# Attention with decayed scores: a wide constant product ahead of each tile's transposes, and the output copy moved from ScalarE to VectorE

## The chip, the core and the metric

The kernel runs on one core of a Trainium2 chip. A core has five engines that run side by side, each through its own list of instructions in order: TensorE (PE in the profile; its weight loads are PEld), VectorE (DVE), ScalarE (ACT), GpSimd (POOL) and SyncE (SP, which issues transfers here). They meet through semaphores only. TensorE writes to PSUM, eight banks of 512 float32 columns on 128 partitions. The metric is the device time of one execution in microseconds (us), the median of several runs.

## The reference, cut to what matters

The program computes three layers in turn on 16 batches of 1024 rows of 64 numbers: a token mixer, an attention with decayed scores, and a routed feed-forward layer. The change touches the attention alone. For each batch and each of 8 heads of 8 channels it computes:

```python
scores = jnp.einsum('bhqd,bhkd->bhqk', q, k) / jnp.sqrt(jnp.float32(dk))
mask = jnp.tril(jnp.ones((s, s), bool))
p_ = jax.nn.softmax(jnp.where(mask, scores, -1e+32), axis=-1) * mask
distcum = jnp.cumsum(p_, axis=-1)
disttotal = p_.sum(-1, keepdims=True)
dist = jnp.sqrt(jnp.clip((disttotal - distcum) * pos, 0.0))   # pos: |i - j|
total_effect = jnp.clip(jnp.exp(dist * gamma), 1e-05, 100000.0)
scores = jnp.where(mask, scores * total_effect, -1e+32)
p = jax.nn.softmax(scores, axis=-1)
out = jnp.einsum('bhqk,bhkd->bhqd', p, v)
```

So each head has two softmaxes with a running sum between them, over a lower triangle of 1024 x 1024.

## The kernel before, in words

`attention_phase` works through 64 groups (NSTEP = 16 batches x 4 pairs of heads). A group has 16 units: two heads, and for each the eight blocks of 128 query rows in the order 7, 0, 6, 1, 5, 2, 4, 3, so wide units (1024, 896, 768, 640 keys) and narrow ones (128 to 512 keys) take turns. Units with an even number are the wide ones. A unit's keys are cut into tiles of up to 512, its second softmax being worked on by tiles: 24 tiles in a group (NT), 1536 in all.

The work is a software pipeline that is written out by hand. In each step `s` an engine does one stage for each of several units; the delay of a stage (MAX, EXP, SCAN and so on, lines 42 to 46) says how many steps behind the newest unit it works. Four groups are one body of a loop, which runs 15 times. What each engine does in a step, in this order:

- TensorE (`pe_step`): scores for the second softmax into `s2` (`pe_back`, lines 594 and 595), after VectorE has read the ones before it; then for each tile of the unit 12 steps back `pe_transposes`: up to four transposes of 128 columns into the bank `tp` (line 646), after ScalarE has emptied that bank, and after them the value products of the tile two before (`pe_values`, line 619), which are collected in the bank `op` for four units; every fourth step `pe_rows` (line 632), which turns the collected products `ot` back into rows; last the scores of the newest unit into `s1` (`pe_front`), after VectorE's scan has freed that buffer.
- ScalarE (`act_step`): the exponential of each transposed tile from `tp` to `pt` (line 684); every fourth step the copy of `op`, 128 x 512, to `ot` in SBUF (line 689); and then the exponentials and logarithms of lines 694 to 708.
- VectorE (`dve_step`): multiply `xe` by `s2` with a running maximum (line 720); every fourth step a copy of 36 columns of `tp` to `o` (line 730, after `pe_rows`); the maximum over a unit's scores `s1` (line 735); the running sum, called the scan (line 744); and two small instructions.
- GpSimd (`pool_step`): three passes over `xe` (lines 759, 765, 770).

`identb` is a 128 x 128 identity in bf16 that the kernel holds from its start. The lines that the change moves or stands beside:

```python
                for i in range(n):
                    last = pe.transpose(tp[k % 2][:, i * P:(i + 1) * P], span(m, u, (j0 + i) * P, (j0 + i + 1) * P), ident[:])
...
                m, u = at(i, c, s, OUT)
                if m and u % 4 == 3:
                    act.wait_ge(sem("products"), m.n * NT + tiles_of(u)[-1] + 1)
                    act.copy(ot[u // 4 % 2][:], op[:]).then_inc(sem("ot"), 1)
```

Of the kernel before, what the change touches and what calls it, by code (L numbers as in the profile page):

```python
# [14 lines left out]
P = 128  # L15
# [22 lines left out]
NT = len(TILES)  # L38
# [7 lines left out]
OUT, ROWS, KEEP = 14, 14, 15  # L46
# [18 lines left out]
def first(m):  # L65
    return isinstance(m.n, int) and m.n == 0
# [6 lines left out]
def tiles_of(u):  # L73
    return [k for k, tile in enumerate(TILES) if tile[0] == u]
# [439 lines left out]
def attention_phase(nc, a, st, hold):  # L514
# [4 lines left out]
    ident, identb, maskb, pos, par, fold = (hold[n] for n in ("ident", "identb", "maskb", "pos", "par", "fold"))  # L519
    with ExitStack() as c:  # L520
# [3 lines left out]
        def sem(n):  # L524
            if n not in names:
                names[n] = c.enter_context(nc.semaphore("b_" + n))
            return names[n]
# [9 lines left out]
        ot = [sb(f"ot{i}", [P, 512]) for i in range(2)]  # L537
# [4 lines left out]
        tp = [c.enter_context(nc.psum_tensor(f"tp{i}", [P, 512], F32)) for i in range(2)]  # L542
        op = c.enter_context(nc.psum_tensor("op", [P, 512], F32))

        def group(i, c):


            if isinstance(i, int) and not 0 <= PER * i + c < NSTEP:
                return None
            return Group(i * PER + c, c % 2, i * (PER // 2) + c // 2, c % HP)  # L550

        def at(i, c, s, delay):

            d, u = divmod(s - delay, NU)
            return group(i, c + d), u

        def span(m, u, k0=0, k1=None):

            lo = START[u] + 1
            return xe[m.p][:, lo + k0:lo + (WIDTH[u] if k1 is None else k1)]  # L560
# [13 lines left out]
        def whole(m, u):  # L574

            return xe[m.p][:, START[u]:START[u] + WIDTH[u] + 1]
# [31 lines left out]
        def pe_values(pe, m, k):  # L608

            u, j0, n = TILES[k]  # L610
            g, qb = UNITS[u]
            pe.wait_ge(sem("exp2"), m.n * NT + k + 1)
            if k == 0:
                pe.wait_ge(sem(f"v_loaded{m.p}"), m.turn * 16 + 16)
            if j0 == 0 and u % 4 == 0 and (u > 0 or not first(m)):
                pe.wait_ge(sem("ot"), m.n * NQ + u // 4)
            for i in range(n):
                j = j0 + i
                last = pe.matmul(op[32 * i:32 * i + VW, (u % 4) * P:(u % 4 + 1) * P],  # L619
                                 vals[m.p][:, j, g * VW:(g + 1) * VW], pt[k % NPT][:, i * P:(i + 1) * P],  # L620
                                 start=j0 == 0, stop=j + 4 > qb)
            last.then_inc(sem("products"), 1)
# [13 lines left out]
        def pe_transposes(pe, m, before, u):  # L636

            pe.wait_ge(sem("shifted"), m.n * NU + u + 1)
            if u % 4 == 2 and (u > 2 or not first(m)):
                pe.wait_ge(sem("o"), m.n * NQ + u // 4)  # L640
            for k in tiles_of(u):
                _, j0, n = TILES[k]
                if not first(m) or k > 1:
                    pe.wait_ge(sem("exp2"), m.n * NT + k - 1)
                for i in range(n):
                    last = pe.transpose(tp[k % 2][:, i * P:(i + 1) * P], span(m, u, (j0 + i) * P, (j0 + i + 1) * P), ident[:])  # L646
                last.then_inc(sem("transposed"), 1)
                if k >= TILES_BEHIND:
                    pe_values(pe, m, k - TILES_BEHIND)
                elif before is not None:  # L650
                    pe_values(pe, before, k - TILES_BEHIND + NT)
# [22 lines left out]
        def act_step(act, i, c):  # L674
            for s in range(NU):
                m, u = at(i, c, s, EXP2)
                if m:

                    for k in tiles_of(u):
                        n = TILES[k][2]  # L680
                        act.wait_ge(sem("transposed"), m.n * NT + k + 1)
                        if not first(m) or k >= NPT:
                            act.wait_ge(sem("products"), m.n * NT + k - NPT + 1)
                        act.activation(pt[k % NPT][:, 0:n * P], tp[k % 2][:, 0:n * P], ACT.Exp, scale=-1.0).then_inc(sem("exp2"), 1)  # L684
                m, u = at(i, c, s, OUT)
                if m and u % 4 == 3:

                    act.wait_ge(sem("products"), m.n * NT + tiles_of(u)[-1] + 1)
                    act.copy(ot[u // 4 % 2][:], op[:]).then_inc(sem("ot"), 1)  # L689
                m, u = at(i, c, s, ROOT)  # L690
                if m and u % 2 == 0:

                    act.wait_ge(sem("log"), m.n * NU + u + 2)
                    act.activation(two(m, u), two(m, u), ACT.Exp, scale=0.5).then_inc(sem("root"), 1)  # L694
                m, u = at(i, c, s, EFFECT)
                if m and u % 2 == 0:
                    act.wait_ge(sem("root"), m.n * (NU // 2) + u // 2 + 1)
                    act.activation(two(m, u), two(m, u), ACT.Exp, scale=rate(m, u)).then_inc(sem("effect"), 1)  # L698
                m, u = at(i, c, s, LOG)
                if m and u % 2 == 0:  # L700
                    for v in (u, u + 1):
                        act.wait_ge(sem("clipped"), m.n * NU + v + 1)
                        act.activation(whole(m, v), whole(m, v), ACT.Ln, scale=rtot[:, m.p, v:v + 1], bias=tiny[:, 0:1]).then_inc(sem("log"), 1)  # L703
                m, u = at(i, c, s, EXP)
                if m:

                    act.wait_ge(sem("negmax"), m.n * NU + u + 1)
                    act.activation(s1[u % 2][:, 0:WIDTH[u]], s1[u % 2][:, 0:WIDTH[u]], ACT.Exp,  # L708
                                   bias=negmax[:, m.p, u:u + 1]).then_inc(sem("exp1"), 1)


        def dve_step(dve, i, c):
            for s in range(NU):
                m, u = at(i, c, s, WEIGH)
                if m:

                    dve.wait_ge(sem("effect"), m.n * (NU // 2) + u // 2 + 1)
                    dve.wait_ge(sem("scores2"), m.n * NU + u + 1)
                    alone(dve, sem)
                    dve.tensor_tensor_reduce(out=span(m, u), in0=span(m, u), in1=s2[:, 0:WIDTH[u]], scale=1.0, scalar=-3.4e38,  # L720
                                             op0=ALU.mult, op1=ALU.max, accum_out=max2[:, m.p, u:u + 1]).then_inc(sem("weighted"), 1)
                m, u = at(i, c, s, KEEP)
                if m and u % 4 == 3:

                    q = u // 4
                    dve.wait_ge(sem("rows"), m.n * NQ + q + 1)
                    if q == 0:
                        dve.wait_ge(sem("o_stored"), m.n * 16 + 1)
                    pairs = o[:, UNITS[u][0], :].rearrange("p (a w) -> p a w", a=4)
                    dve.tensor_copy(pairs[:, 0:4:3, :] if q % 2 == 0 else pairs[:, 1:3, :],  # L730
                                    tp[rows_bank(q)][:, 0:4 * VW].rearrange("p (a w) -> p a w", a=2)).then_inc(sem("o"), 1)
                m, u = at(i, c, s, MAX)
                if m:
                    dve.wait_ge(sem("scores1"), m.n * NU + u + 1)
                    dve.tensor_reduce(negmax[:, m.p, u:u + 1], s1[u % 2][:, 0:WIDTH[u]], AX.X, ALU.max,  # L735
                                      negate=True).then_inc(sem("negmax"), 1)
                m, u = at(i, c, s, SCAN)
                if m:

                    old, _ = at(i, c, s, SCAN + 2 * NU)  # L740
                    if old:
                        dve.wait_ge(sem("transposed"), old.n * NT + tiles_of(u)[-1] + 1)
                    dve.wait_ge(sem("exp1"), m.n * NU + u + 1)
                    dve.tensor_tensor_scan(behind(m, u)[:, ::-1], s1[u % 2][:, 0:WIDTH[u]][:, ::-1],  # L744
                                           zero[:, 0:1].to_broadcast([P, WIDTH[u]]), 0.0, ALU.add, ALU.add).then_inc(sem("scan"), 1)
                    if u % 2 == 1:
                        dve.wait_ge(sem("scan"), m.n * NU + u + 1)
                        dve.reciprocal(rtot[:, m.p, u - 1:u + 1], totals(m, u - 1))
                        dve.tensor_scalar(most[:, m.p, u - 1:u + 1], totals(m, u - 1), limit(m, u), None, ALU.mult).then_inc(sem("rtot"), 1)  # L749
# [556 lines left out]
```

## Time and profile before

| what | value |
|---|---|
| median of 3 runs | 4298.01 us (4287.84 to 4309.74) |
| the profiled execution's own time | 4301.38 us |
| its span, first to last instruction | 4299.3 us |
| mean granted clock of TensorE | 0.845 of full |
| busy over the span: PE, DVE, ACT, POOL | 3461.0, 3515.4, 3530.6, 2894.8 us |

The table's last line is a mean over three phases. Up to about 600 us the token phase runs, from about 3930 us the last layer; between them lies the attention with about 62 of its 64 groups, and it is this stretch that has to be read for the change. "Idle before" in the rows below is the time in which the engine stood still just ahead of instructions of that kind, and after the arrow stands what ended most of it. The granted clock is 1.00 at 2.4 GHz and 0.50 at 1.2 GHz; values between are a stretch that has some of both.

### The profile page before, as it was taken

The page shows a single profiled execution, that of the slowest core. Times are in us where ns is not written, and L with a number is a line of the kernel's source. Part 1 is how long each engine was busy: PE and PEld are TensorE (multiplying, and loading weights), DVE is VectorE, ACT ScalarE, POOL GpSimd, SP SyncE. Part 2 cuts the span into 40 slices and gives each one's busy share as a digit, 9 for nine tenths or more (in the row PEclk, how much of TensorE's full clock was granted, in tenths as well). Part 3 has the DMA queues.
Part 4 walks back from the last instruction along what each step waited for, and adds up shares of the span by engine and source line. Part 5 has one row for each costly group of instructions (what it writes and reads, how often), then busy time and mean ns, then how long its engine had stood idle before and what let it go on. Part 6 is the DMA issues. An engine that isn't in the chain of part 4 may idle for free. (4 is left out here: it accounts for less than half of the span.)

```text
span 4299.3 us, 85756 instructions
## 1 busy us (share of the span) xinstructions
PE 3461.0 (81%) x24768; PEld 1715.5 (40%) x24768; DVE 3515.4 (82%) x6167; ACT 3530.6 (82%) x5175; POOL 2894.8 (67%) x3124
## 2 busy tenths in 40 slices
PE   6888758878787878888878787878787878888798
PEld 2333224444444434444444443444444444444443
DVE  5676678888888988888888888888898888888476
ACT  1222269999999999999999999999999999999444
POOL 0101168888787888887878788878787878888100
PEclk9999968888888888887778888887788878888899
DMA  2222200000000000000000000000000000000121
GB/s 95 62 59 62 52 27 16 15 16 15 16 15 16 15 16 15 16 15 16 15 16 15 16 15 16 15 16 15 16 15 16 15 16 15 16 15 9 35 53 35
DMA packets 90057, 102.65 MB, mean 24 GB/s; under 512 B 25792, under 2 KB 58944, under 8 KB 89024
## 3 DMA queue, kind: packets, MB, share of 16 engines
q1 hardware_dynamic: 89536, 96.64, 8.1%
q8 instruction: 212, 3.47, 0.3%
q14 instruction: 309, 2.53, 0.2%
HBM read 66.20 MB, written 30.41 MB: 22 GB/s over the span
## 5 line engine op out<-in xcount | busy, mean ns | idle before, releaser
L770 POOL TENSOR_TENSOR xe<-xe,pos 128x1024 f32<-128x1024 f32 (+7 forms) x1024 | 1348.7, 1317 | 167.4 <-DVE xe L744 156.5
L744 DVE TENSOR_TENSOR_SCAN xe<-s,zero 128x1024 f32<-128x1024 f32 (+7 forms) x1024 | 1378.5, 1346 | 12.4 <-ACT s L708 10.8
L594 PE MATMUL s<-ks,qs 96*128 96x512 bf16 (+3 forms) x3072 | 965.1, 385 | 505.9 <-DVE max L720 301.0
L646 PE MATMUL tp<-ident,xe 128*128 128x128 f32 x4608 | 996.9, 336 | 112.2 <-ACT pt L684 103.0
L765 POOL TENSOR_SCALAR xe<-xe,most 128x1024 f32<-128x1024 f32 (+7 forms) x1024 | 759.7, 742 | 398.4 <-DVE most L749 397.5
L735 DVE TENSOR_REDUCE negmax<-s 128x1 f32<-128x1024 f32 (+7 forms) x1024 | 771.4, 753 | 245.4 <-PE s L595 236.7
L708 ACT ACTIVATE s<-s,negmax 128x1024 f32<-128x1024 f32 (+7 forms) x1024 | 787.8, 769 | 127.3 <-DVE negmax L735 126.8
L703 ACT ACTIVATE xe<-xe,tiny,rtot 128x1025 f32<-128x1025 f32 (+7 forms) x1024 | 862.2, 927 | 0.0
L720 DVE CUSTOM_DVE_ANT_0 xe<-xe,s 128x1024 f32<-128x1024 f32 (+7 forms) x1024 | 754.7, 737 | 88.6 <-issue 82.2
L759 POOL TENSOR_SCALAR xe<-xe,max 128x1024 f32<-128x1024 f32 (+7 forms) x1024 | 764.6, 747 | 72.5 <-DVE max L720 72.4
L684 ACT ACTIVATE pt<-tp 128x512 f32<-128x512 f32 (+3 forms) x1536 | 763.6, 552 | 46.2 <-PE tp L646 25.2
L619 PE MATMUL op<-pt,vals 128*9 128x128 f32 x9216 | 719.8, 314 | 75.1 <-ACT ot L689 74.1
L646 PEld LDWEIGHTS tp<-ident,xe 128*128 128x128 f32 x4608 | 615.4, 169 | 412.1 <-issue 195.7
L698 ACT ACTIVATE xe<-xe,par 128x1154 f32<-128x1154 f32 x512 | 677.6, 1323 | 0.0
L594 PEld LDWEIGHTS s<-ks,qs 96*128 96x128 bf16 x3072 | 259.8, 111 | 974.9 <-DVE max L720 500.2
L694 ACT ACTIVATE xe<-xe 128x1154 f32<-128x1154 f32 x512 | 635.7, 1242 | 0.0
L595 PE MATMUL s<-maskb,identb 128*128 128x128 bf16 x2048 | 498.7, 247 | 0.0
L619 PEld LDWEIGHTS op<-pt,vals 128*9 128x9 f32 x9216 | 177.0, 90 | 413.5 <-issue 254.8
L632 PEld LDWEIGHTS tp<-fold,ot 128*128 128x128 f32 x2048 | 277.3, 210 | 61.2 <-issue 60.3
L632 PE MATMUL tp<-fold,ot 128*128 128x9 f32 x2048 | 301.0, 275 | 0.7 <-ACT ot L689 0.7
L595 PEld LDWEIGHTS s<-maskb,identb 128*128 128x128 bf16 x2048 | 225.3, 110 | 173.6 <-issue 92.7
L223 POOL TENSOR_TENSOR rest<-qk,part 128x1024 f32<-128x1024 f32 x16 | 34.1, 2129 | 326.4 <-DVE part L271 326.4
(140 smaller groups left out, 2456.5 us busy)
## 6 DMA issues: line engine op xcount, KB each, us to landing
qs<-qk_parts SPq DMA_DIRECT2D x384, 48.0 KB
ks<-qk_parts SPq DMA_DIRECT2D x384, 48.0 KB
qk_parts<-part SPq DMA_DIRECT2D x96, 128.0 KB, 2.2
xT<-in_xT SPq DMA_DIRECT2D x32, 256.0 KB, 3.7
value_rows<-va SPq DMA_DIRECT2D x64, 72.0 KB, 1.6
vals<-value_rows SPq DMA_DIRECT2D x64, 72.0 KB, 1.8
attended_rows<-o SPq DMA_DIRECT2D x64, 72.0 KB, 1.6
os<-attended_rows SPq DMA_DIRECT2D x16, 288.0 KB, 2.9
```

The lines of the kernel that those rows point to most:

```text
L594: pe.matmul(dst[:, lo:hi], q, ks[m.p][g][:, lo:hi], start=True, stop=hi < w)
L619: last = pe.matmul(op[32 * i:32 * i + VW, (u % 4) * P:(u % 4 + 1) * P], vals[m.p][:, j, g * VW:(g + 1) * VW], pt[k % NPT][:, i * P:(i + 1) ...
L646: last = pe.transpose(tp[k % 2][:, i * P:(i + 1) * P], span(m, u, (j0 + i) * P, (j0 + i + 1) * P), ident[:])
L684: act.activation(pt[k % NPT][:, 0:n * P], tp[k % 2][:, 0:n * P], ACT.Exp, scale=-1.0).then_inc(sem("exp2"), 1)
L703: act.activation(whole(m, v), whole(m, v), ACT.Ln, scale=rtot[:, m.p, v:v + 1], bias=tiny[:, 0:1]).then_inc(sem("log"), 1)
L708: act.activation(s1[u % 2][:, 0:WIDTH[u]], s1[u % 2][:, 0:WIDTH[u]], ACT.Exp, bias=negmax[:, m.p, u:u + 1]).then_inc(sem("exp1"), 1)
L720: dve.tensor_tensor_reduce(out=span(m, u), in0=span(m, u), in1=s2[:, 0:WIDTH[u]], scale=1.0, scalar=-3.4e38, op0=ALU.mult, op1=ALU.max, ac ...
L735: dve.tensor_reduce(negmax[:, m.p, u:u + 1], s1[u % 2][:, 0:WIDTH[u]], AX.X, ALU.max, negate=True).then_inc(sem("negmax"), 1)
L744: dve.tensor_tensor_scan(behind(m, u)[:, ::-1], s1[u % 2][:, 0:WIDTH[u]][:, ::-1], zero[:, 0:1].to_broadcast([P, WIDTH[u]]), 0.0, ALU.add, ...
L759: pool.tensor_scalar(span(m, u), span(m, u), -1.0, max2[:, m.p, u:u + 1], ALU.mult, ALU.add).then_inc(sem("shifted"), 1)
L765: pool.tensor_scalar(span(m, u), span(m, u), most[:, m.p, u:u + 1], 0.0, ALU.min, ALU.max).then_inc(sem("clipped"), 1)
L770: pool.tensor_tensor(span(m, u), span(m, u), pos[:, T - WIDTH[u]:T], ALU.mult).then_inc(sem("far"), 1)
```

## The change: what it does

Two edits, both in the attention. In `pe_transposes`, after the wait for the free bank and ahead of a tile's transposes, one matrix product of the identity with four copies of itself (bf16, 512 columns) fills the whole bank `tp`. The transposes then write over it; its columns that no transpose covers are not read. And the copy of `op` to `ot` goes from ScalarE, after the tiles' exponentials, to VectorE, after the weighting pass (`WEIGH`) and ahead of `KEEP` and `MAX`. Some line numbers shift in the changed kernel: the new product is line 645 there, the transposes 647, the weighting pass 716, the new copy 722, the maximum 736.

```diff
--- before.py
+++ after.py
@@ -642,6 +642,7 @@
                 _, j0, n = TILES[k]
                 if not first(m) or k > 1:
                     pe.wait_ge(sem("exp2"), m.n * NT + k - 1)
+                pe.matmul(tp[k % 2][:].rearrange("p (a b) -> p a b", a=4), identb[:], identb[:].unsqueeze(1).to_broadcast([P, 4, P]), start=True, stop=True)
                 for i in range(n):
                     last = pe.transpose(tp[k % 2][:, i * P:(i + 1) * P], span(m, u, (j0 + i) * P, (j0 + i + 1) * P), ident[:])
                 last.then_inc(sem("transposed"), 1)
@@ -682,11 +683,6 @@
                         if not first(m) or k >= NPT:
                             act.wait_ge(sem("products"), m.n * NT + k - NPT + 1)
                         act.activation(pt[k % NPT][:, 0:n * P], tp[k % 2][:, 0:n * P], ACT.Exp, scale=-1.0).then_inc(sem("exp2"), 1)
-                m, u = at(i, c, s, OUT)
-                if m and u % 4 == 3:
-
-                    act.wait_ge(sem("products"), m.n * NT + tiles_of(u)[-1] + 1)
-                    act.copy(ot[u // 4 % 2][:], op[:]).then_inc(sem("ot"), 1)
                 m, u = at(i, c, s, ROOT)
                 if m and u % 2 == 0:
 
@@ -719,6 +715,11 @@
                     alone(dve, sem)
                     dve.tensor_tensor_reduce(out=span(m, u), in0=span(m, u), in1=s2[:, 0:WIDTH[u]], scale=1.0, scalar=-3.4e38,
                                              op0=ALU.mult, op1=ALU.max, accum_out=max2[:, m.p, u:u + 1]).then_inc(sem("weighted"), 1)
+                m, u = at(i, c, s, OUT)
+                if m and u % 4 == 3:
+
+                    dve.wait_ge(sem("products"), m.n * NT + tiles_of(u)[-1] + 1)
+                    dve.tensor_copy(ot[u // 4 % 2][:], op[:]).then_inc(sem("ot"), 1)
                 m, u = at(i, c, s, KEEP)
                 if m and u % 4 == 3:
 
```

On VectorE, just inside the loop's body, before the change; s_0 and s_1 are the two buffers of the first scores, and the 128x1 reduction of s_0 is that of a wide unit:

```order
L744 SCALAR_TENSOR_TENSOR xe<-s_0,zero 128x640 [waits b_exp1,b_transposed]
L717 REGISTER_ALU
L718 REGISTER_ALU [waits b_effect]
L720 ISA xe,max<-xe,s 128x640 [waits b_scores2]
L720 ISA max 128x1
L734 ISA
L735 TENSOR_REDUCE negmax<-s_0 128x1 [waits b_scores1]
```

The same place after it:

```order
L716 ISA xe,max<-xe,s 128x640 [waits b_scores2]
L716 ISA max 128x1
L721 ISA
L722 COPY ot<-op 128x512 [waits b_products]
L735 ISA
L736 TENSOR_REDUCE negmax<-s_0 128x1 [waits b_scores1]
```

The copy stands between the weighting pass of a wide unit and the reduction of the next wide one (1024 or 768 columns).

On TensorE, one step with two tiles before (s1_0 is a buffer of the first scores, tp0 and tp1 the two tile banks, pt1 and pt2 two of the three buffers of exponentials):

```order
L646 MATMUL tp1<-ident,xe0 128x128 [waits b_exp2,b_o,b_shifted]
L646 MATMUL tp1<-ident,xe0 128x128 x3
L619 MATMUL op<-pt1,vals0 9x128 [waits b_exp2]
L619 MATMUL op<-pt1,vals0 9x128 x3
L646 MATMUL tp0<-ident,xe0 128x128 [waits b_exp2]
L646 MATMUL tp0<-ident,xe0 128x128 x2
L619 MATMUL op<-pt2,vals0 9x128 [waits b_exp2]
L594 MATMUL s1_0<-ks10,qs10 128x512 [waits b_scan]
```

The same step after:

```order
L645 MATMUL tp1<-identb 128x512 [waits b_exp2,b_o,b_shifted]
L647 MATMUL tp1<-ident,xe0 128x128 x4
L619 MATMUL op<-pt1,vals0 9x128 [waits b_exp2]
L619 MATMUL op<-pt1,vals0 9x128 x3
L645 MATMUL tp0<-identb 128x512 [waits b_exp2]
L647 MATMUL tp0<-ident,xe0 128x128 x3
L619 MATMUL op<-pt2,vals0 9x128 [waits b_exp2]
L594 MATMUL s1_0<-ks10,qs10 128x512 [waits b_scan]
```

The new product takes over the wait for the free bank that the first transpose had, and one stands before every tile. Two of them lie between the second scores and the first scores of a wide unit.

## Rows read from the trace of the kernel before

**Rows 1.** The page, part 2: granted clock in 40 slices.
```profile
PEclk9999968888888888887778888887788878888899
```

**Rows 2.** Windows, core 0: length, busy time (instructions) per engine, clock, DMA share, GB/s.
```profile
600.00:3930.00 3330.00, 2694.45 (x20422) 1392.16 (x20418) 2887.14 (x5229) 3188.55 (x4731) 2743.96 (x2987) 0.82 0.05 15
```

**Rows 3.** Lines, 600 to 3930 us: count, busy us, mean ns, idle before, releasers.
```profile
L689 ACT COPY ot<-op 128x512 f32<-128x512 f32 x249 | 159.4, 640 | 1.1
L708 ACT ACTIVATE s<-s,negmax 128x640 f32<-128x640 f32 x996 | 767.3, 770 | 99.0 <-DVE negmax L735 98.6
L735 DVE TENSOR_REDUCE negmax<-s 128x1 f32<-128x512 f32 x996 | 750.6, 754 | 227.3 <-PE s L595 218.8
L730 DVE COPY o<-tp 128x36 f32<-128x36 f32 x249 | 48.1, 193 | 109.0 <-PE tp L632 107.3
L720 DVE CUSTOM_DVE_ANT_0 xe<-xe,s 128x384 f32<-128x384 f32 x996 | 734.2, 737 | 79.0 <-issue 78.1
L594 PE MATMUL s<-ks,qs 96*128 96x512 bf16 (+3 forms) x2988 | 935.6, 384 | 452.8 <-DVE max L720 296.1 <-DVE xe L744 135.1
L646 PE MATMUL tp<-ident,xe 128*128 128x128 f32 x4482 | 970.0, 336 | 109.6 <-ACT pt L684 101.0 <-POOL xe L759 7.4
L619 PE MATMUL op<-pt,vals 128*9 128x128 f32 x8968 | 701.1, 314 | 73.2 <-ACT ot L689 72.3
```

**Rows 4.** Timeline, 1131 us: the loop's turn (start, length, idle before in brackets).
```profile
1131.03 0.56 DVE L720 CUSTOM_DVE_ANT_0 xe<-xe,s 128x384 f32<-128x384 f32 x1 [5.97 <-issue]
```

**Rows 5.** Timeline, 1376 to 1381 us: around one copy of op.
```profile
1375.82 1.22 DVE L735 TENSOR_REDUCE negmax<-s 128x1 f32<-128x1024 f32 x1
...
1377.47 0.55 PE L646 MATMUL tp<-ident,xe 128*128 128x128 f32 x3 [1.07 <-ACT pt L684]
1377.49 0.68 ACT L689 COPY ot<-op 128x512 f32<-128x512 f32 x1
...
1378.22 0.41 PE L619 MATMUL op<-pt,vals 128*9 128x128 f32 x8 [0.20 <-ACT ot L689]
...
1380.24 0.19 DVE L730 COPY o<-tp 128x36 f32<-128x36 f32 x1 [1.08 <-PE tp L632]
```

**Rows 6.** Lines by form, 600 to 3930 us: three widths of the maximum.
```profile
L735 DVE TENSOR_REDUCE negmax<-s 128x1 f32<-128x1024 f32 x125 | 153.0, 1224 | 54.8 <-PE s L595 52.0
L735 DVE TENSOR_REDUCE negmax<-s 128x1 f32<-128x768 f32 x124 | 118.2, 954 | 68.8 <-PE s L595 67.6
L735 DVE TENSOR_REDUCE negmax<-s 128x1 f32<-128x512 f32 x125 | 85.5, 684 | 1.6 <-PE s L595 1.3
```

**Rows 7.** Timeline of PE at full clock (1361 to 1372 us).
```profile
1361.54 0.60 PE L646 MATMUL tp<-ident,xe 128*128 128x128 f32 x4
...
1372.13 0.39 PE L594 MATMUL s<-ks,qs 96*128 96x512 bf16 x1
1372.36 0.22 PE L595 MATMUL s<-maskb,identb 128*128 128x128 bf16 x1
```

**Rows 8.** Timeline of PE at half clock (1380 to 1385 us).
```profile
1380.12 0.31 PE L595 MATMUL s<-maskb,identb 128*128 128x128 bf16 x1
1380.22 0.63 PE L594 MATMUL s<-ks,qs 96*128 96x512 bf16 x1
...
1384.70 1.06 PE L646 MATMUL tp<-ident,xe 128*128 128x128 f32 x4
```

**Rows 9.** Windows at full clock, at half clock, and the token phase; columns as in rows 2.
```profile
1360.00:1366.00 6.00, 4.10 (x37) 1.97 (x37) 5.93 (x13) 6.00 (x10) 5.64 (x7) 1.00 0.00 0
1380.20:1384.80 4.60, 4.60 (x27) 2.21 (x25) 3.87 (x6) 4.60 (x9) 3.71 (x4) 0.50 0.16 51
0.00:300.00 300.00, 244.84 (x1124) 88.03 (x1124) 189.85 (x207) 71.20 (x82) 26.11 (x20) 0.98 0.26 72
```

## The prediction

> **What bounds the kernel now.** I first read the page's row of the granted clock [rows 1]: about nine tenths in the first slices and the last, seven or eight tenths in most of those between, so the attention is the phase in which TensorE is slowed, and it fills the stretch from 600 to 3930 us. The change is in that phase alone, so I took the busy times of that stretch by themselves [rows 2]: of 3330 us ScalarE is busy 3188.6 (96%), VectorE 2887.1 (87%), TensorE 2694.5 (81%). The reader is to see that ScalarE has 141 us of idle time left, VectorE 443 and TensorE 636. ScalarE is the tightest, by a margin that the mean over the whole span (82% for three engines alike) does not show.
>
> Then I read who waits for whom [rows 3]. VectorE's idle time is 218.8 us ahead of the maximum, for first scores from TensorE, 107.3 us ahead of the small copy, for the turned rows from TensorE, and 78.1 us of "issue". The last is not a wait for an engine: one of them, of 5.97 us, is in [rows 4], at the turn of the loop, and 14 turns of some 5.6 us make the 78. The change leaves these as they are; the loop's body gets 96 more products on TensorE and 16 copies go from one engine's body to another's, which I cost at nothing there. TensorE in turn waits 173 us for ScalarE (101.0 for an emptied tile bank, 72.3 for the copy `ot`) and 431 us for VectorE. ScalarE waits 98.6 us for VectorE, some of it behind the turns of the loop.
>
> So the three form a ring, and a wait put down to TensorE can have its root in ScalarE. [rows 5] show one such case: TensorE stands still 1.07 us because ScalarE has not emptied the tile bank, then 0.20 us for the copy, and as a result the small copy on VectorE waits 1.08 us for the turned rows. That is why I take ScalarE for the bound and much of VectorE's idle time for its echo.
>
> **The copy that leaves ScalarE.** There are 256 in the program (64 groups of 4), 249 of them in this stretch: 159.4 us of ScalarE's time [rows 3]. ScalarE falls to 3029 us busy. If it stayed the bound, the stretch would shorten by as much. I take 150 us, since some of the echo cannot vanish (ends: 100, were a third of VectorE's waits TensorE's own, and 159).
>
> **The copy that arrives on VectorE.** No row shows a 128x512 copy out of PSUM there. The nearest are the maximum over 512 columns, 684 ns [rows 6], which also reads PSUM, and the copy of 36 columns, 193 ns [rows 3]; ends 0.45 and 0.69 us, I take 0.65, nearer to the row of the same width. 249 x 0.65 = 162 us. It stands just ahead of the maximum of a 1024 or a 768 unit, and there VectorE now waits 52.0 + 67.6 = 119.6 us for scores [rows 6]. A wait there covers the copy. As the echo of ScalarE shrinks these waits too, I count half, 60 us. Net on VectorE +102 us (ends: 249 x 0.45 - 60 = +52, and 249 x 0.69 with no cover = +172). Its own wait is for value products that TensorE gives out a step earlier, so I cost it at nothing; were TensorE late, the maximum behind it would wait anyway. Behind it are queued the maximum, the scan and the small copy. TensorE gets `ot` earlier than from ScalarE, which stands in the 150.
>
> **The wide products.** One per tile, 1536 in all. At full clock a 512-column product of bf16 takes 0.39 us and a 128-column one 0.22 [rows 7]; that is 0.44 ns per column, and as work behind work 512 columns cost 0.23 us. At half clock it is 0.63 and 0.31 [rows 8], so 0.43 us. Its weights are the same identity each time and load while other work runs. It stands behind the wait for the bank, so it cannot fill that wait, and it delays the transposes. In full stretches TensorE has room: in the one of [rows 9] it is busy 4.10 of 6.00 us while VectorE is busy 5.93, so there I let nothing through. In half stretches it has none: 4.60 of 4.60 us busy, VectorE 3.87. If half clock is left for 20% of the time (next part), 307 products of 0.43 us are 131 us, of which I let 75 reach the path, as some fall where VectorE is not waiting. Ends: nothing, and half of all product time, 205 us (1229 x 0.23 + 307 x 0.43 = 415).
>
> **The clock.** The stretch has 0.82 [rows 2], which is full clock for 64% of it and half for 36%. The token phase has 0.98 with TensorE busy 82% [rows 9], no more than here (81%). So busy time alone does not keep the clock up; what differs is that the attention's busy time is latency and small pieces, with short stops. A wide product streams 512 columns without one, 24 times in a group of some 53 us. I take a clock of 0.90, the middle between 0.82 and 0.98; half clock then holds for 20% of the time. In the half-clock stretch of [rows 9] VectorE is busy 84% of the time, in the full-clock one 99%. So moving 16% of the stretch from one to the other gives 0.15 x 0.16 x 3330 = 80 us (ends: nothing, and 0.15 x 0.36 x 3330 = 180 for a clock of 1.00).
>
> **The sum.** -150 + 102 + 75 - 80 = -53 us. Against the profiled execution's own time of 4301.4 us this is 4248; that execution lies 3 us above the median of the runs shown, so I say 4245 us, 1.2% faster. VectorE would then be the tightest: 2887 + 162 = 3049 us busy in a stretch of 3277, with ScalarE at 3029.
>
> **Rival A, slower: TensorE becomes the late one.** The clock stays at 0.82, because the low stretches come from the waits and the turns of rows between. Then 0.36 x 1536 x 0.43 + 0.64 x 1536 x 0.23 = 464 us are added and TensorE is busy 3158 of 3330 us. The place is the step with two tiles: both products lie between the second scores and the first scores of the wide unit, and VectorE's maximum waits for those. It decides once more than about a quarter of the products' time gets through; with a quarter, 116 us, and no gain of the clock, the sum is -150 + 102 + 116 = +68: 4366 us. For it speaks that TensorE has no idle time at all in the half-clock stretch [rows 9]. Against it speak the 431 us in which it waits for VectorE [rows 3].
>
> **Rival B, no change: VectorE takes ScalarE's place.** Its work of 3049 us, the 78 of the loop's turns, the 107 for turned rows (which need TensorE's own work) and half of the 219 for scores make 3344 us against 3330: 4312 us. For it speaks that its waits are only partly an echo; against it the case of [rows 5].
>
> **Rival C, much faster: the clock stays at full.** Then -150 + 102 + 0 - 180 = -228, which ScalarE's 3029 us and its stops of about 100 us cut to -200: 4098 us. For it speaks the token phase's 0.98. Against it speak the stops at the loop's turns and at the rows, which the products do not fill. The Trainium skill (TensorE: Matmul & The Clock Gate, Part 4: PE-mode transpose) says that transposes do not count as activity for the clock; by that rule more than a third of this phase's TensorE time counts for nothing now, and a bf16 product ahead of each would be what was missing. The trace goes part of the way with it: the attention, which has the transposes, has the lower clock, yet the full-clock stretch of [rows 9] has them too.
>
> **Chances.** The forecast 0.50, A 0.22, B 0.20, C 0.08. This measurement can hardly tell a change under 0.5% (21 us) from none. The forecast's own range is 4195 to 4300. Faster than by 0.5%: 0.42 of the forecast, 0.08 of C and 0.02 of B make 0.52. Slower: 0.20 of A, 0.08 of B and 0.01 of the forecast make 0.29. The rest, 0.19, is within 0.5%. The range 4155 to 4365 leaves out C and about half of A.
>
> **What would show it.** In the profile after: ScalarE busy about 3029 us in the attention, with longer waits for VectorE's maximum; copies of about 0.65 us on VectorE, and less idle time ahead of the 1024 and 768 maxima than 55 and 69 us; TensorE's waits for ScalarE well under 173 us; a granted clock of about 0.90 in the attention; the loop's turns still near 5.6 us. The prediction is wrong if the clock stays within 0.02 of 0.82 (A), if it goes above 0.95 (C), or if VectorE's idle time stays above 350 us (B).

## The result, and the profile after

The changed kernel takes 4146.5 us (median of 4 runs, 4137.9 to 4159.6) against 4303.8 us of the kernel before in the same comparison: a ratio of 0.9643, interval 0.9601 to 0.9685, 3.6% faster. The forecast was 4245 us with a range from 4155 to 4365. The direction was right; the gain is more than twice the one forecast, and the time lies some 8 us below the range.

The page after, part 2 (the clock in 40 slices), and the windows view of the attention, whose columns are those of [rows 2]:

```profile
PEclk9999969999999999899999899999999989899899
600.00:3780.00 3180.00, 2663.38 (x21871) 1398.15 (x21869) 2979.78 (x5471) 3055.24 (x4477) 2739.88 (x2984) 0.94 0.05 16
```

This stretch holds 995 scans where the one of [rows 2] holds 996, so the two compare almost directly: 3180 against 3330 us. The clock is 0.94 where it was 0.82. VectorE is busy 94% of the time (87% before) and ScalarE 96%, as before, but of a shorter stretch. TensorE is busy 84%. ScalarE is still the fullest of the three.

The lines view of the same stretch, the groups that answer to [rows 3]:

```profile
L722 DVE COPY ot<-op 128x512 f32<-128x512 f32 x249 | 170.5, 685 | 28.6 <-PE op L619 28.1
L704 ACT ACTIVATE s<-s,negmax 128x384 f32<-128x384 f32 x995 | 804.9, 809 | 70.1 <-DVE negmax L736 70.0
L736 DVE TENSOR_REDUCE negmax<-s 128x1 f32<-128x640 f32 x995 | 746.6, 750 | 77.4 <-PE s L595 69.3 <-issue 3.1
L731 DVE COPY o<-tp 128x36 f32<-128x36 f32 x248 | 47.8, 193 | 14.6 <-PE tp L632 8.2
L716 DVE CUSTOM_DVE_ANT_0 xe<-xe,s 128x768 f32<-128x768 f32 x995 | 736.1, 740 | 51.4 <-issue 27.6 <-ACT xe L694 16.6
L594 PE MATMUL s<-ks,qs 96*128 96x512 bf16 (+3 forms) x2984 | 838.1, 345 | 267.8 <-DVE max L716 205.0 <-DVE xe L745 30.0
L645 PE MATMUL tp<-identb 128*128 128x512 bf16 x1492 | 615.2, 412 | 248.9 <-ACT pt L685 243.1 <-POOL xe L760 5.6
L647 PE MATMUL tp<-ident,xe 128*128 128x128 f32 x4475 | 780.8, 286 | 0.0
```

Read from the top: the copy is recorded with 685 ns on VectorE. VectorE's wait for first scores, ahead of the maximum, fell from 218.8 to 69.3 us, and its wait for turned rows, ahead of the small copy, from 107.3 to 8.2. Together 249 us of waits went, and 171 us of copies came, with a new wait of 28 us ahead of them. The mean transpose takes 286 ns where it took 336, since more of them run at full clock. And TensorE waits 243 us for ScalarE to empty a tile bank, where it waited 101 for that and 72 for the copy. So TensorE's wait for ScalarE has grown while VectorE's waits for TensorE have shrunk: I read it as TensorE now arriving early.

The same place as in [rows 5], in the timeline of the kernel after:

```profile
1344.36 0.69 DVE L722 COPY ot<-op 128x512 f32<-128x512 f32 x1
1344.51 0.39 PE L594 MATMUL s<-ks,qs 96*128 96x512 bf16 x1
...
1344.97 1.21 DVE L736 TENSOR_REDUCE negmax<-s 128x1 f32<-128x1024 f32 x1
...
1346.03 0.39 PE L645 MATMUL tp<-identb 128*128 128x512 bf16 x1 [1.07 <-ACT pt L685]
...
1346.25 0.49 PE L647 MATMUL tp<-ident,xe 128*128 128x128 f32 x3
1346.67 0.41 PE L619 MATMUL op<-pt,vals 128*9 128x128 f32 x8
1347.01 1.06 PE L632 MATMUL tp<-fold,ot 128*128 128x9 f32 x8
```

TensorE waits for ScalarE's exponentials the same 1.07 us as in [rows 5]. But `ot` was written 1.6 us before the value products, which wait for no copy, and the turned rows (line 632) follow at once. VectorE's maximum starts 0.61 us after the copy did (1344.97 against 1344.36), so the records of the two overlap a little.

### The profile page after: what moved, and what is told of

Same layout as the page of the kernel before. It is cut to its first block and busy times, and to the rows that moved or that the text cites. A ratio compares the mean times of both kernels' runs of the same rounds, so it can differ in the third digit from the quotient of the medians.

```text
span 4151.3 us, 88903 instructions
## 1 busy us (share of the span) xinstructions
PE 3436.7 (83%) x26304; PEld 1726.7 (42%) x26304; DVE 3615.0 (87%) x6423; ACT 3398.1 (82%) x4919; POOL 2893.4 (70%) x3124
## 5 line engine op out<-in xcount | busy, mean ns | idle before, releaser
L594 PE MATMUL s<-ks,qs 96*128 96x512 bf16 (+3 forms) x3072 | 866.1, 346 | 316.5 <-DVE max L716 208.2
L704 ACT ACTIVATE s<-s,negmax 128x1024 f32<-128x1024 f32 (+7 forms) x1024 | 828.0, 809 | 97.5 <-DVE negmax L736 97.2
L699 ACT ACTIVATE xe<-xe,tiny,rtot 128x1025 f32<-128x1025 f32 (+7 forms) x1024 | 882.0, 966 | 0.0
L685 ACT ACTIVATE pt<-tp 128x512 f32<-128x512 f32 (+3 forms) x1536 | 803.7, 591 | 60.0 <-PE tp L647 50.5
L645 PE MATMUL tp<-identb 128*128 128x512 bf16 x1536 | 633.3, 412 | 253.3 <-ACT pt L685 246.5
L647 PE MATMUL tp<-ident,xe 128*128 128x128 f32 x4608 | 804.3, 286 | 0.0
L694 ACT ACTIVATE xe<-xe,par 128x1154 f32<-128x1154 f32 x512 | 697.4, 1362 | 0.0
L619 PE MATMUL op<-pt,vals 128*9 128x128 f32 x9216 | 641.0, 284 | 0.2 <-ACT pt L685 0.2
L595 PE MATMUL s<-maskb,identb 128*128 128x128 bf16 x2048 | 458.8, 228 | 0.0
L645 PEld LDWEIGHTS tp<-identb 128*128 128x128 bf16 x1536 | 154.2, 100 | 534.5 <-ACT pt L685 351.4
```

What stands on the lines that cost most here:

```text
L594: pe.matmul(dst[:, lo:hi], q, ks[m.p][g][:, lo:hi], start=True, stop=hi < w)
L645: pe.matmul(tp[k % 2][:].rearrange("p (a b) -> p a b", a=4), identb[:], identb[:].unsqueeze(1).to_broadcast([P, 4, P]), start=True, stop=True)
```

## The experiments

Ratios are to the kernel before, run on the same chip in the same rounds; not all of them ran on the same chip, so only ratios are compared between them. Times are medians, clocks and rows those of the one profiled execution. First the two halves of the change, each alone.

**The copy alone** (e1). The kernel after without the product:

```diff
-                pe.matmul(tp[k % 2][:].rearrange("p (a b) -> p a b", a=4), identb[:], ...)
```

> Only the copy is moved from ScalarE to VectorE; no wide products. Theory 1 (the clock is the larger part: VectorE was held by TensorE in half-clock stretches): the clock stays near 0.82, VectorE gets 170 us more work and still waits, so the time is 4260 to 4320 us (0 to 1% faster), with ScalarE under 93% busy in the attention. Theory 2 (ScalarE was the bound and its relief is nearly all of the gain): 4150 to 4200 us, 2.5 to 3.5% faster, at the old clock.

Measured: 4199.8 us, ratio 0.9758 (0.9742 to 0.9774). Two thirds of the whole gain come from the copy alone, at a clock of 0.859 over the span (0.845 before). The profiled execution is the fastest of the five, at 4185.7 us; the clocks of the other four are 0.846 to 0.851. The time lies at the very edge of theory 2's range (and its 2.4% just under the 2.5% named), far from theory 1's; ScalarE is busy for 95% of the attention, not the under 93% of theory 1. Its widths of the maximum, in the lines view by form of 600 to 3810 us, and its small copy:

```profile
L735 DVE TENSOR_REDUCE negmax<-s 128x1 f32<-128x1024 f32 x125 | 152.0, 1216 | 9.8 <-PE s L595 9.5
L735 DVE TENSOR_REDUCE negmax<-s 128x1 f32<-128x896 f32 x124 | 135.3, 1091 | 58.0 <-PE s L595 57.4
L735 DVE TENSOR_REDUCE negmax<-s 128x1 f32<-128x768 f32 x124 | 117.1, 944 | 0.0
L735 DVE TENSOR_REDUCE negmax<-s 128x1 f32<-128x640 f32 x124 | 101.9, 822 | 55.2 <-PE s L595 55.2
L730 DVE COPY o<-tp 128x36 f32<-128x36 f32 x248 | 47.5, 192 | 6.9 <-PE tp L632 6.6
```

Before, the 1024 and the 768 ones are in [rows 6], and the other two wide ones were:

```profile
L735 DVE TENSOR_REDUCE negmax<-s 128x1 f32<-128x896 f32 x125 | 136.1, 1089 | 34.9 <-PE s L595 34.6
L735 DVE TENSOR_REDUCE negmax<-s 128x1 f32<-128x640 f32 x124 | 101.9, 822 | 55.5 <-PE s L595 55.5
```

The copy stands ahead of the 1024 and the 768 maxima, and there the wait fell from 119.6 to 9.5 us. Ahead of the 640 one, where no copy stands, it stayed at 55 us, and ahead of the 896 one it rose from 35 to 57. Over all widths VectorE's wait for first scores fell by 88 us, from 218.8 to 130.9. The small copy's wait of 107 us is down to 6.6.

**The wide products alone** (e2): the kernel before, with the product of the change and the copy left on ScalarE.

> Only the wide products are added; the copy stays on ScalarE. Theory 1: the clock rises to 0.93 to 0.95 as with the whole change, but ScalarE, 96% busy before, holds the time: 4230 to 4290 us (0.3 to 1.6% faster). Theory 2: the clock rises too, the products cost as much as they give back: 4290 to 4340 us, 0 to 1% slower.

Measured: 4308.8 us, ratio 1.0012 (1.0001 to 1.0022), clock 0.913. The clock rose and nothing was gained, which is the case of theory 2, whose range holds it. The windows and lines views say why:

```profile
600.00:3930.00 3330.00, 2740.51 (x21865) 1441.74 (x21864) 2876.24 (x5220) 3180.62 (x4721) 2747.78 (x2983) 0.91 0.05 16
L736 DVE TENSOR_REDUCE negmax<-s 128x1 f32<-128x640 f32 x994 | 749.9, 754 | 211.8 <-PE s L595 205.8
L731 DVE COPY o<-tp 128x36 f32<-128x36 f32 x248 | 48.3, 195 | 132.4 <-PE tp L632 132.4
```

ScalarE is as full as before (3181 of 3330 us). VectorE's wait for first scores fell by 13 us, and the one for turned rows rose by 25. The clock is 0.91, under the 0.93 to 0.95 of theory 1. So the halves do not add: alone they give -2.4% and +0.1%, together -3.6%. Once the copy is on VectorE the products are worth 1.2 points. ScalarE's share of busy time doesn't tell the two cases apart (96% here, 95% in e1). Whether it is its relief or the copy's new place that lets the products pay was not tested: no kernel has the products with the copy moved and ScalarE's load kept.

**Is it ScalarE's relief or the copy's place?** Four kernels ask this. The first leaves the copy on ScalarE but makes it the first thing of its step (e9):

```diff
         def act_step(act, i, c):
             for s in range(NU):
+                m, u = at(i, c, s, OUT)
+                if m and u % 4 == 3:
+                    act.wait_ge(sem("products"), ...)
+                    act.copy(ot[u // 4 % 2][:], op[:]).then_inc(sem("ot"), 1)
                ...                    # tile exponentials; the copy block behind them is gone
```

> The kernel before with nothing but the copy's place changed: it stays on ScalarE, but as the first thing of its step, ahead of the tile exponentials in place of behind them. ScalarE's load is unchanged. Theory 'load' (the copy-only kernel gained 2.4% because ScalarE was relieved): no change, 4290 to 4320 us, ScalarE still 96% busy. Theory 'place' (it gained because the turned rows no longer come late, the wait ahead of VectorE's small copy having gone from 107 to 7 us): that wait falls under 30 us here too and the time to 4220 to 4270 us.

Measured: 4352.0 us, ratio 1.0104 (1.0086 to 1.0123). Neither theory: it got 1% slower. The rows:

```profile
L680 ACT COPY ot<-op 128x512 f32<-128x512 f32 x248 | 154.6, 623 | 67.3 <-PE op L619 67.2
L646 PE MATMUL tp<-ident,xe 128*128 128x128 f32 x4470 | 984.0, 340 | 216.4 <-ACT pt L689 200.2 <-POOL xe L759 9.1
L730 DVE COPY o<-tp 128x36 f32<-128x36 f32 x248 | 48.0, 194 | 119.4 <-PE tp L632 117.4
```

There ScalarE waits for the products, and the tile exponentials behind the copy come later: TensorE's wait for an emptied bank doubled from 101 to 200 us, and the turned rows are no earlier. At this place the early copy on ScalarE makes the exponentials late. The run therefore doesn't separate load from place.

The second is the copy on VectorE, but behind the maximum (e12), without products:

```diff
-   (copy block)                       # ahead of KEEP and MAX
     m, u = at(i, c, s, MAX)
     ...
+   (copy block)
     m, u = at(i, c, s, SCAN)
```

> The copy alone on VectorE, without the wide products, but behind the maximum in place of ahead of it. ScalarE is relieved as in the copy-only kernel (4199.8 us, ratio 0.976). Theory 'load': 4190 to 4220 us again. Theory 'cover and place' (the copy is cheap because it fills the wait for first scores ahead of the wide maxima and because it comes early): 4240 to 4290 us, with the wait ahead of the maximum back near 220 us.

Measured: 4293.9 us, ratio 0.9965 (0.9948 to 0.9981), just above the range of "cover and place". ScalarE is relieved as in e1, and only 0.35% is gained:

```profile
L736 DVE COPY ot<-op 128x512 f32<-128x512 f32 x248 | 168.0, 677 | 0.0
L730 DVE TENSOR_REDUCE negmax<-s 128x1 f32<-128x640 f32 x995 | 749.5, 753 | 210.3 <-PE s L595 201.7 <-issue 0.3
L619 PE MATMUL op<-pt,vals 128*9 128x128 f32 x8946 | 694.7, 312 | 156.9 <-DVE ot L736 154.8
L703 ACT ACTIVATE s<-s,negmax 128x640 f32<-128x640 f32 x994 | 736.1, 741 | 163.7 <-DVE negmax L730 163.7
```

The wait for first scores is back at 202 us, TensorE waits 155 us for the copy (72 before), and ScalarE's wait for VectorE has grown from 99 to 164 us. By form the picture is less simple than "the cover is gone":

```profile
L730 DVE TENSOR_REDUCE negmax<-s 128x1 f32<-128x1024 f32 x125 | 153.1, 1225 | 49.8 <-PE s L595 46.1
L730 DVE TENSOR_REDUCE negmax<-s 128x1 f32<-128x768 f32 x124 | 117.6, 948 | 5.5 <-PE s L595 5.4
```

The wait ahead of the 1024 maxima is there as before (46 us), but the one ahead of the 768 ones went here too (67.6 to 5.4), with no copy in front of it, and turned up ahead of the 896 and 640 ones (70 and 69 us, from 35 and 55). And the turned rows come earlier than before as well: the small copy waits 35 us for them, not 107. So part of what e1 seems to cover at the 768 maxima leaves that place wherever on VectorE the copy stands.

The third is e1 again, with a copy in SBUF that nothing reads left at ScalarE's old place (e13):

```diff
+                if m and u % 4 == 3:
+                    act.copy(spare[:], pos[:, 0:512])
```

> The copy-only kernel (copy on VectorE ahead of the maximum, no wide products; ratio 0.976), but at its old place ScalarE makes a copy of 128x512 in SBUF that nothing reads, so its load stays as before. If the relief of ScalarE carries the gain of the copy-only kernel: the ratio goes back to 0.99 to 1.005. If the cover on VectorE and the earlier turned rows carry it: 0.974 to 0.982, with the wait ahead of the small copy still under 30 us. Between: both.

Measured: 4271.7 us, ratio 0.9905 (0.9887 to 0.9924). It lies at the edge of the first case and is better read as "both": of the 2.4% of e1, 0.95% stays when ScalarE keeps its load, and 1.5% goes with it. (The idle copy takes 673 ns where the real one took 640.) The small copy's wait is 19.6 us, under the 30 that were named, and the one for first scores 89.8. So relief with the copy at a late place gives 0.35%, the early place without relief 0.95%, and both 2.4%, more than their sum. The 0.35% is not the relief alone: it has 168 us of copies on VectorE and TensorE's longer wait for them in it.

The fourth makes the copy twice on VectorE, in the whole change (e8):

```diff
+                    dve.tensor_copy(spare[:], op[:])
                     dve.tensor_copy(ot[u // 4 % 2][:], op[:]).then_inc(sem("ot"), 1)
```

> The whole change, with a second copy of op on VectorE ahead of the first, into a buffer that nothing reads: 256 more copies of 0.685 us, 175 us. If VectorE is the bound after the change (94% busy in the attention): 4280 to 4320 us. If such a copy is still covered by waits ahead of the wide maxima: 4150 to 4210 us.

Measured: 4405.5 us, ratio 1.0205 (1.019 to 1.0221): 242 us above the change by the ratios ((1.0205 - 0.9643) x 4304), for 175 us of copies. It lies above the ranges of both theories. VectorE is not the fuller for it: busy 3087 of 3420 us, 90%. Its wait for first scores rose from 69 to 240 us, all of it ahead of the 896 and 640 maxima, the wide ones with no copy in front:

```profile
L738 DVE TENSOR_REDUCE negmax<-s 128x1 f32<-128x896 f32 x124 | 135.3, 1091 | 136.2 <-PE s L596 136.2
L738 DVE TENSOR_REDUCE negmax<-s 128x1 f32<-128x640 f32 x124 | 102.2, 824 | 104.3 <-PE s L596 104.3
```

Ahead of the 1024 and 768 maxima, where both copies stand, the wait is nothing, but after the change it had been 3.7 us there already: nothing was left for a second copy to fill. The waits ahead of the 896 and 640 maxima had been 62 and 3 us. So the second copy costs its own time and delays the ring besides. The clock fell with it, to 0.881; how much of the 242 us goes with the clock was not separated. A gap covers one piece of work, once.

**What in the filler counts: width, kind or amount.** Each of these is the whole change with something else in place of the wide product. 128 columns (e3) and 256 (e14):

```diff
-                pe.matmul(tp[k % 2][:] ..., identb[:], ... [P, 4, P]), start=True, stop=True)
+                pe.matmul(tp[k % 2][:, 0:P], identb[:], identb[:], start=True, stop=True)
```

> The whole change, but the added product has 128 columns in place of 512. Theory 1, and the width is what raises the clock: the clock is 0.84 to 0.88 and the time 4200 to 4260 us. If a further instruction ahead of each tile were enough, whatever its width: the clock 0.93 or more and the time 4130 to 4150 us.

> The whole change with a product of 256 columns in place of 512. By the series so far (none: ratio 0.976 at clock 0.859; 128 columns: 0.972 at 0.883; 512: 0.964 at 0.938) the clock is 0.90 to 0.91 and the ratio 0.967 to 0.972. If one float32 transpose, which takes as much of the array, is no worse a filler, it would have to be the 0.9795 of the one-transpose kernel.

Measured: 128 columns 0.972 (0.9701 to 0.974) at a clock of 0.883; 256 columns 0.978 (0.976 to 0.98) at 0.884. The first has a clock just above the range for the width and a better time than it (4182.7 us); the second has less clock and more time than its range, and comes close to the one-transpose kernel, as its alternative said.

Float32 transposes of the identity, two (e4), one (e6), three (e7) and four (e10):

```diff
+                for _ in range(2):
+                    pe.transpose(tp[k % 2][:, 0:P], ident[:], ident[:])
```

> The whole change, but in place of the wide product two transposes of the identity in float32, which by the rows of before (four transposes in 0.60 us at full clock) take about as much of the array's time. If transposes count for the clock as products do: clock 0.92 to 0.95, time 4140 to 4180 us. If they don't count: clock 0.80 to 0.84, time 4280 to 4400 us, since TensorE then has the extra work at the old clock.

> The whole change with one filler transpose in place of the wide product, half the array's time of two. If a transpose weighs more for the clock than a product of the same array time: the clock is near 0.93 and the time 4120 to 4150 us, no worse than the change's. If only the array's time counts: the clock is that of the 128-column to 512-column products, 0.88 to 0.92, and the time 4150 to 4180 us.

> Three filler transposes in place of the wide product. If the clock is all but restored by two (0.951), the third only costs: 4135 to 4170 us. If it still brings something: under 4125 us.

> Four filler transposes in place of the wide product. The series so far is one: 0.9795 of the kernel before at clock 0.887, two: 0.9595 at 0.951, three: 0.9549 at 0.965. If the clock is the whole of it, four give 0.97 to 0.98 and a ratio of 0.950 to 0.956. If their own time (0.11 us each at full clock) now weighs more: 0.957 to 0.970.

And the wide product twice (e5):

> The whole change with the wide product given twice ahead of each tile. If the clock still had something to give: 0.95 or more, and 4120 to 4150 us, as with the filler transposes (clock 0.951, 4128.6 us). If the products' own time on TensorE now weighs more: the clock 0.95 or more too, but 4170 to 4230 us.

Measured: two transposes 4128.6 us, with the clock at the top of the range for "they count" (0.951) and a better time than it. One transpose has the clock of its second case (0.887) but 4227.4 us, far slower than either range. Three are at 4116.2 us, the case in which the third still brings something. Four give 0.9721 (0.9698 to 0.9744), just above the worse range. Two products give 4153.6 us, between the two ranges.

All ten kernels that have every copy on VectorE ahead of the maximum and differ in nothing but the filler. The time on the array is at full clock and per tile: 0.44 ns per bf16 column [rows 7], and 0.11 us per transpose, since three take 0.49 us and four 0.60.

| filler | array, us per tile | clock | ratio |
|---|---|---|---|
| none (e1) | 0 | 0.859 | 0.9758 |
| product, 128 columns (e3) | 0.06 | 0.883 | 0.9720 |
| product, 256 columns (e14) | 0.11 | 0.884 | 0.9780 |
| 1 transpose (e6) | 0.11 | 0.887 | 0.9795 |
| product, 512 columns (the change) | 0.23 | 0.938 | 0.9643 |
| 2 transposes (e4) | 0.22 | 0.951 | 0.9595 |
| 3 transposes (e7) | 0.33 | 0.965 | 0.9549 |
| 6 less the tile's own (e15) | 0.33 | 0.966 | 0.9571 |
| 4 transposes (e10) | 0.44 | 0.967 | 0.9721 |
| 2 products, 512 columns (e5) | 0.45 | 0.970 | 0.9627 |

Three things can be read. One transpose and 256 columns, the same time on the array, give the same clock and, within their intervals, the same time. At 0.44 us it is otherwise: four transposes and two products have nearly the same clock, but the transposes are 40 us slower ((0.9721 - 0.9627) x 4304), for a reason that was not looked for. The gain is not smooth: 0.11 us of filler is worse than 0.06, and 0.22 is clearly better than both. Against no filler one transpose is worse by a hair (0.9776 to 0.9814 against 0.9742 to 0.9774), and for 256 columns the intervals overlap. And past 0.33 us the clock has next to nothing left to give, while the filler's own time still costs. The three-transposes kernel, at 4116.2 us or 0.9549 (0.9534 to 0.9563), beats both kernels of this case. Its windows row, and its maximum, against the kernel with four:

```profile
600.00:3740.00 3140.00, 2754.81 (x24912) 1706.98 (x24910) 2981.61 (x5481) 3061.02 (x4487) 2749.46 (x2992) 0.98 0.06 17
L737 DVE TENSOR_REDUCE negmax<-s 128x1 f32<-128x640 f32 x996 | 749.9, 753 | 33.4 <-PE s L595 24.9
L723 DVE COPY ot<-op 128x512 f32<-128x512 f32 x249 | 171.8, 690 | 45.0 <-PE op L619 38.3
```

```profile
600.00:3820.00 3220.00, 2891.22 (x26380) 1879.89 (x26381) 2956.47 (x5478) 3066.77 (x4483) 2738.66 (x2988) 0.98 0.05 16
L737 DVE TENSOR_REDUCE negmax<-s 128x1 f32<-128x512 f32 x996 | 748.1, 751 | 82.9 <-PE s L595 81.4
L723 DVE COPY ot<-op 128x512 f32<-128x512 f32 x249 | 172.0, 691 | 110.9 <-PE op L619 110.5
```

With four, TensorE is 90% busy and late: VectorE waits 110 us for value products ahead of the copy and 81 us for first scores, where it waits 38 and 25 with three. The clock in the attention is 0.98 in both.

**Where the filler stands** (e15): transposes by the size of the tile, `for _ in range(6 - n)`, 3 on average.

> Filler transposes by the size of the tile: two ahead of a full tile of four transposes, up to five ahead of a tile of one, so that each tile has six; 3 on average, as in the three-transposes kernel (ratio 0.955, clock 0.965). If only the sum of the filler counts: 0.953 to 0.957. If filler ahead of the full tiles is the dear one, since TensorE is late there: 0.945 to 0.953.

Measured: 4126.9 us, 0.9571 (0.955 to 0.9592), at the upper end of the case in which only the sum counts; its interval overlaps that of the even three.

**The copies shared** (e11): three transposes, and every second copy back on ScalarE.

```diff
-                if m and u % 4 == 3:      # VectorE
+                if m and u % 8 == 3:      # VectorE; ScalarE takes u % 8 == 7 at its old place
```

> Three filler transposes, and the copies shared: every second one on ScalarE as before, the others on VectorE. With VectorE at 95% and ScalarE at 97% busy after three transposes, theory 'VectorE is the bound now' says faster than the three-transposes kernel's 0.9549: 0.945 to 0.953. Theory 'both are at their limit': slower, 0.958 to 0.970, since ScalarE gets 80 us back.

Measured: 4270.8 us, ratio 0.9921 (0.9891 to 0.9952), far worse than either theory. Half of the copies are 82 us of ScalarE's time (124 x 662 ns), 2.5% of the attention, and giving them back cost 3.7% of the whole. The small copy's wait is back at 77 us and the one for first scores at 187, and the clock in the attention is 0.94 in place of 0.98. I read it as each copy on ScalarE bringing the late rows with it and uncovering a gap of VectorE; which of the two weighs more was not tested.

## Why the prediction was right or wrong, point by point

**The bound.** ScalarE was named as the tightest engine and TensorE's share in VectorE's waits as partly its echo. The runs bear this out in part: the products alone gave nothing while ScalarE kept its load (e2), and the load put back took 1.5 points of 2.4 (e13). But the relief with the copy at a late place gave 0.35% (e12). "-150 us for the relief" was therefore no term that stands by itself. And that VectorE would be the tightest afterwards (3049 us busy, ScalarE 3029) did not come: measured are 2980 and 3055.

**The copy on VectorE: the step that failed most.** The price was nearly right (0.65 us; the record has 0.685, and the next instruction starts 0.61 after it). Its cover was mis-sized: I counted 60 us, half of the waits ahead of the 1024 and 768 maxima, with the reason that the echo would shrink them as well. They fell by 110 us in e1, and over all widths, with the rise at 896, the wait fell by 88. And the wait for turned rows, 107 us, was left where it was, although [rows 5] show it as a consequence of when TensorE gets on: it fell to 6.6. That an earlier `ot` stands "in the 150" hid this second term. In e1 the two waits together fell by 189 us, for 171 us of copies and 26 of a new wait ahead of them, where the forecast had VectorE pay 102 net. The two terms of the copy, -150 + 102, made -48 us; the copy alone measured -104 (0.0242 x 4304), and the difference of 56 us is a little over half of the 101 us by which the forecast of -53 missed the measured -154 (0.0357 x 4304). With VectorE's net cost put at nothing the sum would have said -150 for the copy, too much: the relief and the cover are not separate terms.

**The wide products and the clock.** The forecast for both on top was +75 - 80 = -5 us; measured is 1.2 points, some 50 us (0.9758 to 0.9643), which is the other 45 us. The clock was forecast at 0.90 in the attention and came out at 0.94: that is the second mis-sized term. A least-squares fit over the ten kernels of the table (an estimate, with residuals up to some 20 us) costs each us of filler at 0.23 us and each 0.01 of the clock over the span at 19 us. By it the wide products cost some 80 us, close to the 75 forecast, and the clock's rise from 0.859 to 0.938 gives back some 150 us, not 80. That makes -70 where -50 was measured, so the split is rough; no run changes the clock and nothing else. The argument "no room at half clock, room at full" was not tested by itself, and it can't hold as it stands: at a clock of 0.98 in the attention the fourth transpose still cost 74 us ((0.9721 - 0.9549) x 4304), so filler at full clock is not free. What failed is the step to 0.90, the plain middle of two rows, and its price by two short stretches.

**Rival A** did not happen; the clock rose. The nearest to it is the one-transpose kernel, which has 0.03 more of the clock than no filler and is yet 16 us slower ((0.9795 - 0.9758) x 4304). **Rival B**, no change because VectorE takes over, fell with the waits that it counted: of its 107 us for turned rows and 110 for scores, 8 and 69 were left. VectorE did become tight, with 94% busy, but ScalarE is still the fuller with 96%. **Rival C** is the nearest in time (4098). Its clock of 1.00 was not reached, and its term for the copy is the same too small one, so it came near partly by luck: a gain of the clock that was too large stands against a gain of the copy that was too small.

**The signs that were named.** The clock of 0.94 keeps inside the bounds of 0.84 and 0.95, VectorE's idle time is 200 us and so under 350, and the wait ahead of the 1024 and 768 maxima went to 3.7 us. Two signs came out the other way. ScalarE was to wait longer for VectorE's maximum, and waits 70 us where it waited 99. TensorE's waits for ScalarE were to fall well under 173 us, and rose to 243. I read both as TensorE being less often late than forecast; no run takes them apart. VectorE's busy time rose by 93 us and not by 162; 48 of the difference lie in one instruction of 128x2 (line 749, in the changed kernel 750), recorded with 174 us before and 126 after, for a reason that no run shows.

**Transposes and the clock.** The one-transpose kernel has the clock of a 256-column product (0.887 and 0.884), and two transposes have no less than the 512 columns (0.951 and 0.938). The Trainium skill (TensorE: Matmul & The Clock Gate, Part 4: PE-mode transpose) says that the full clock does not engage for transposes, which do not count as busy in the same way. By that rule these fillers should have left the clock at the 0.859 of no filler; the runs decide against it here, for float32 transposes.

**The loop's turn** was costed as unchanged. Before, its 78 us all stood as "issue" ahead of the weighting pass; after, 27.6 us of issue and 16.6 of waiting for ScalarE are there (15 times in all) and 28.1 ahead of the copy (14 times), 72 together. If these are the turns, as their count suggests, the cost moved in the rows and hardly changed in size.

## What to carry to other kernels

Where several engines form a ring, the place of an instruction is worth as much as its engine: the same copy gave 2.4% ahead of a wait, 0.35% behind it, and more than its own time when it was doubled. Before pricing a moved instruction, list the waits at its new place by form and see which of them it fills and whose work it lets start earlier. A filler that raises TensorE's clock need not pay: the same products gave nothing with the copy on ScalarE and 1.2 points once it was on VectorE, and ScalarE's share of busy time was 95 to 96% both times. Its amount has an optimum that has to be measured: here 0.22 to 0.33 us per tile, with 0.11 us doing worse than 0.06.

## What the runs showed of the hardware that I had not expected

Float32 transposes of a constant hold the granted clock up as well as bf16 products of the same time on the array do (0.887 against 0.884 at 0.11 us per tile, 0.967 against 0.970 at 0.44). And the clock answered in a jump: about 0.885 for 0.06 as for 0.11 us of filler per tile, then 0.94 to 0.95 for 0.22. Why it jumps there was not tested, and neither was whether the filler's data matter.

The records of ScalarE's instructions overlap, and by an amount that differs between kernels. The exponential over first scores (line 704 in the kernel after) and the tile exponential (line 685) together have 1586 us by their records in the kernel after, and the same two have 1457 us in e1, for nearly the same count; yet ScalarE's total busy time, in which overlaps count once, is 3055 us against 3060. What makes the records longer was not found. It is a reason to compare busy time by windows and not by adding up means.
